# First attention: operands of 96 rows, a first unit projected directly, value products in blocks of 256 columns, row copies spread over the units, loops written out

## The chip, the cores and the metric

The kernel runs on one core of a Trainium2 chip. The metric is the device time of one execution in microseconds (us), from the first to the last instruction with what lies around it. Engines are named as in the profile: PE (TensorE; PEld its weight loads), DVE (VectorE), ACT (ScalarE), POOL (GpSimd), SP (SyncE, which here issues DMAs).

## What is computed

A decoder of two layers on x of shape (2, 1024, 128), each layer an attention and a feed-forward part with a layer norm ahead and a residual behind. The change touches only the first attention:

```python
def _L0_attn_ref(x, Wq, Wk, Wv):          # x is layer-normed; NH = 16 heads, DK = DV = 8
    q = (x @ Wq.T).reshape(B, S, NH, DK).transpose(0, 2, 1, 3)
    k = x @ Wk.T                          # one key and one value head for all 16 query heads
    v = x @ Wv.T
    dist = jnp.einsum('bhqd,bkd->bhqk', q, k) / np.sqrt(DK)
    dist = jax.nn.softmax(dist, axis=-1)
    att = jnp.einsum('bhqk,bkd->bhqd', dist, v)
    return att.transpose(0, 2, 1, 3).reshape(B, S, 128)
```

Behind it follow a mixture of 8 experts, a second attention and a last feed-forward part, which both kernels do alike.

## The kernel before

The 2048 tokens are 4 chunks of 512; the 16 heads are 4 groups of 4. A **unit** is one group of one chunk: 16 units, and in each 8 key tiles of 128 keys (`kt`). Each float32 query or key is split into three bfloat16 parts (high, middle, low), and the nine products of parts are stacked along the contraction: 9 x 8 = 72 rows, then three mark rows that carry the negated maximum of the row, also in three parts. Keys are projected straight into the stacked layout (`k_op`). Queries are projected once per chunk, split by ACT (`split`), DVE (`take_q_high`) and POOL (`low`) into `q_parts`, and then copied by DMA, nine copies of 128 KB a chunk from SP (`copies`), into the rows of `arena` (`q_op`).

Each unit has, on PE:

- **maxima** (`maximum`, L360): 16 tiles (128 queries x 1024 keys of a head) in two halves of 512 columns each, into `pair_banks`; DVE reduces each (L594). They run more than a unit ahead of use.
- `negated` (L390): the 16 x 128 maxima, split by POOL (`parts`), are turned by PE, copied by ACT (L526, `neg_t`) and put into the mark rows by one DMA from SP (L727). The next unit's scores wait for it (`s_ndma`).
- **scores** (`scores`, L373): for each key tile and head one product 128 keys x 512 queries, into `banks[0]` and `banks[1]` in turn; ACT takes the exponential of each (L519) into `probs`. Scores of head 2 wait for the exponential of head 0, and so on.
- **values** (`values`, L380): for each key tile, one step late, four float32 products of 32 x 512, one per head, in four column strips of the array.
- `outputs` (L404): four transposes; DVE divides and adds to `x` (`add_result`, L608 to L614).

PE's order within a key tile is written out by hand:

```python
for h in range(HG):
    scores(u, kt, h, bt)
    for n in ((0, 1), (), (2,), (3,))[h]:
        part_of_maximum(kt, n)
    if h == 1:
        ...
                values(u, kt - 1, bt)
```

Ahead of unit 0 lie the norms and projections of all four chunks and 20 tiles of maxima (16 of unit 0, `EARLY` = 4 of unit 1). The first of them waits for the nine copies of chunk 0; SP issues the copies of chunks 0, 1 and 2, then the mark rows of unit 0, then the copies of chunk 3. Most units run in hardware loops (`Fori`). In the last unit there are no maxima left, and the layer norm of the next part is done between the key tiles (`NORM_TURNS`, `NORM_RSTDS`), while POOL splits the first two experts' weights, which SP loads behind the last mark rows.

Of the kernel before, what the change touches and what calls it, by code (L numbers as in the profile page):

```python
# [181 lines left out]
def build(nc, x_in, wq0, wk0, wv0, marks0, rw, rb, gate_w, up_w, down_w, wqk1, wv1, wo1, g1, wg2, wu2, wd2, out):  # L182
    ctx = ExitStack()
    with ctx:
# [3 lines left out]
        def sem(name):  # L188
# [7 lines left out]
            "parts": sb("parts", [P, 4, 3, CH], BF16),  # L196
# [9 lines left out]

        arena = sb("arena", [STACK, UNITS * HG * CH], BF16)
# [34 lines left out]
        def router_products(pe, tiles):  # L242
# [3 lines left out]
            for t in tiles:  # L246
# [4 lines left out]
        first_attention(nc, ctx, sb_first, sem, b, norms, norm_banks, banks, pair_banks, arena, split,  # L251
                        router_products, w_up, s_exp_w, s_gu, probs, work, ident16,
                        s_x, s_w0, x_dram, wq0, wk0, wv0, marks0,
# [9 lines left out]

        y_sb = sb("y_sb", [P, PAIRS + 1, SEQ])
# [7 lines left out]
def first_attention(nc, ctx, sb, sem, b, norms, norm_banks, banks, pair_banks, arena, split_ops, router_products, w_up,  # L272
                    s_exp_w, s_gu, probs, work, ident16,
                    s_x, s_w0, x_dram, wq0, wk0, wv0, marks0, later_loads):
# [3 lines left out]
    q_op = arena[:, :].rearrange("r (u h n) -> r u h n", u=UNITS, h=HG)  # L278
    q_rows = arena[:, :].rearrange("r (c m) -> r c m", c=CHUNKS)
    k_op = sb("k_op", [STACK, TOKENS], BF16)  # L280
    v_op = sb("v_op", [P, TILES, 32])
    wq_sb, wk_sb, wv_sb = sb("wq0_sb", [P, P]), sb("wk0_sb", [P, STACK]), sb("wv0_sb", [P, DH0])


    k_marks = sb("k_marks", [STACK, 3])
    q_parts = b["parts"]
    k_high, k_middle = (sb(f"k_{n}", [STACK, CH], BF16) for n in ("high", "middle"))
    q_rest = work[:, 0:CH]
    k_rest = work[0:STACK, CH:2 * CH]
    tops = sb("tops", [P, UNITS, TPC, HG])  # L290
    zero = sb("zero", [P, TPC, HG])
    neg, neg_rest = sb("neg", [P, TPC, HG]), sb("neg_rest", [P, TPC, HG])
    neg_parts = sb("neg_parts", [P, TPC, 3, HG], BF16)
    neg_t = sb("neg_t", [3 * HG, CH], BF16)
# [5 lines left out]
    s_zeroed, s_const = sem("s_zeroed"), sem("s_const")  # L300
    s_qproj, s_qhi, s_qrest, s_qmid, s_qlo = (sem(f"s_q_{n}") for n in ("proj", "hi", "rest", "mid", "lo"))
    s_kproj, s_khi, s_krest, s_kmid, s_k = (sem(f"s_k_{n}") for n in ("proj", "hi", "rest", "mid", "op"))
    s_copied = [sem("s_copied0"), sem("s_copied1")]
    COPIES = 16 * len(PRODUCTS0)
    s_vproj, s_v = sem("s_vproj"), sem("s_v")

    s_mx, s_red = sem("s_mx"), sem("s_red")  # L310
    s_neg, s_nhi, s_nrest, s_nmid, s_nparts = (sem(f"s_n_{n}") for n in ("neg", "hi", "rest", "mid", "parts"))
# [4 lines left out]


    with nc.Block() as block:
        MAXES = TPC * HG


        PROJECT_K, PROJECT_Q = 3, 6


        NORM_TURNS, NORM_RSTDS = (3, 4, 6), (1, 2, 5)
        K_HIGH, Q_HIGH, K_MIDDLE = 5, 9, 11
        EARLY = 4
        EXPS = HG * KT

        def score_bank(u, h):  # L330

            if isinstance(u, int) and u == UNITS - 1 and h >= 2:
                return pair_banks[h - 2][:, 1, :]
            return banks[h % 2][:, :]

        @block.tensor
        def _(pe):
            def project_k(c):

                pe.wait_ge(norm.done, c + 1)  # L340
                if c:
                    pe.wait_ge(s_krest, c)
                nc.tensor.matmul(banks[3][0:STACK, :], wk_sb[:], xnT[:, CH * c:CH * (c + 1)],
                                 start=True, stop=True).then_inc(s_kproj, 1)

            def project_q_v(c):
                if c:
                    pe.wait_ge(s_qrest, c)
# [35 lines left out]
            def negated(u):  # L384

                pe.wait_ge(s_nparts, u + 1)
                if not (isinstance(u, int) and u <= 1):
                    pe.wait_ge(s_added, u - 1)
# [1125 lines left out]
```

## Time and profile before

| | |
|---|---|
| median of 3 runs | 1083.3 us (1082.77 to 1083.42) |
| the profiled execution | 1080.6 us; span of its instructions 1078.6 us |
| PE busy | 975.4 us, 90% of the span |
| DVE, ACT, POOL busy | 666.3, 596.6, 93.8 us |
| mean granted clock of TensorE | 0.94 |

Busy shares are averages over stages. A busy PE is not PE at its peak: the end of a matmul is modelled, so the pace is read from the starts of successive rows. "[3.01 <-DMA ...]" at the end of a row of the timeline is the idle time of that engine just before it and what ended it.

### The profile page before, as it was taken

The page shows a single profiled execution, that of the slowest core. Times are in us where ns is not written, and L with a number is a line of the kernel's source. Part 1 is how long each engine was busy: PE and PEld are TensorE (multiplying, and loading weights), DVE is VectorE, ACT ScalarE, POOL GpSimd, SP SyncE. Part 2 cuts the span into 40 slices and gives each one's busy share as a digit, 9 for nine tenths or more (in the row PEclk, how much of TensorE's full clock was granted, in tenths as well). Part 3 has the DMA queues.
Part 4 walks back from the last instruction along what each step waited for, and adds up shares of the span by engine and source line. Part 5 has one row for each costly group of instructions (what it writes and reads, how often), then busy time and mean ns, then how long its engine had stood idle before and what let it go on. Part 6 is the DMA issues. An engine that isn't in the chain of part 4 may idle for free. (4 is left out here: it accounts for less than half of the span.)

```text
span 1078.6 us, 17107 instructions
## 1 busy us (share of the span) xinstructions
PE 975.4 (90%) x5144; PEld 434.2 (40%) x5144; DVE 666.3 (62%) x1146; ACT 596.6 (55%) x1016; POOL 93.8 (9%) x147
## 2 busy tenths in 40 slices
PE   3459999999999999978999995799899899989998
PEld 2202222222222222226888882233233363333386
DVE  6467787777878778665655573355456456545533
ACT  3116777777777777773222233467567527656631
POOL 5100000000000000030131302000000000000000
PEclk9658999999999999988999995799899899989999
DMA  2553000000000000012010107523242222400001
GB/s 57 61 65 38 1 0 0 0 1 2 1 1 0 1 0 1 2 30 67 16 29 15 29 1 87 65 32 45 33 49 32 32 32 33 55 7 0 0 1 40
DMA packets 31412, 25.91 MB, mean 24 GB/s; under 512 B 3536, under 2 KB 31120, under 8 KB 31376
## 3 DMA queue, kind: packets, MB, share of 16 engines
q1 hardware_dynamic: 31376, 25.44, 16.2%
q8 instruction: 22, 0.36, 0.1%
q14 instruction: 14, 0.11, 0.1%
HBM read 6.88 MB, written 1.05 MB: 7 GB/s over the span
## 5 line engine op out<-in xcount | busy, mean ns | idle before, releaser
L594 DVE TENSOR_REDUCE tops<-pair 128x1024 f32 (+1 forms) x256 | 303.8, 1220 | 80.5 <-PE pair L360 79.6
L519 ACT ACTIVATE probs<-bank 128x512 f32<-128x512 f32 x496 | 277.0, 596 | 101.3 <-PE bank L373 96.3
L1225 ACT ACTIVATE probs<-pair 128x1024 f32<-128x1024 f32 x192 | 151.2, 812 | 107.3 <-PE pair L1105 106.8
L373 PE MATMUL bank<-arena,k_op 96*128 (+1 forms) x496 | 191.5, 390 | 12.5 <-DMA arena<-neg_t 6.8
L360 PE MATMUL pair<-k_op,arena 96*128 96x512 bf16 x512 | 179.7, 397 | 20.2 <-DVE tops L594 10.4
L1121 PE MATMUL bank<-probs,v_sb 128*64 128x512 f32 (+3 forms) x768 | 169.5, 522 | 0.0
L380 PE MATMUL bank<-probs,v_op 128*32 128x512 f32 x1024 | 138.2, 612 | 3.6 <-ACT probs L519 2.4
L373 PEld LDWEIGHTS bank<-arena,k_op 96*128 96x128 bf16 x496 | 48.1, 97 | 193.0 <-ACT probs L519 144.2
L1317 DVE TENSOR_SCALAR probs<-probs 128x1024 f32<-128x1024 f32 (+3 forms) x160 | 86.4, 540 | 39.3 <-ACT probs L1225 37.7
L1105 PE MATMUL pair<-arena 96*128 (+4 forms) x384 | 98.6, 340 | 6.9 <-DMA arena<-parts 6.4
L798 PE MATMUL pair<-x_parts,w_parts 128*128 128x512 f32 x384 | 98.8, 407 | 4.1 <-DVE work L881 2.5
L853 ACT ACTIVATE work<-pair 128x512 f32<-128x512 f32 x64 | 38.1, 598 | 104.9 <-PE pair L798 104.9
L1312 DVE SCALAR_TENSOR_TENSOR probs<-probs,w_down 128x256 f32<-128x256 f32 x128 | 53.9, 421 | 60.2 <-ACT probs L1225 58.1
L798 PEld LDWEIGHTS pair<-x_parts,w_parts 128*128 128x128 f32 x384 | 71.2, 192 | 18.6 <-DVE work L881 2.9
L360 PEld LDWEIGHTS pair<-k_op,arena 96*128 (+1 forms) x512 | 45.6, 100 | 63.9 <-DVE tops L594 22.4
L881 DVE TENSOR_TENSOR work<-work,pair 128x512 f32<-128x512 f32 x64 | 43.6, 685 | 41.3 <-ACT work L853 41.3
L1105 PEld LDWEIGHTS pair<-arena 96*128 (+1 forms) x384 | 29.2, 100 | 97.5 <-issue 82.3
L1121 PEld LDWEIGHTS bank<-probs,v_sb 128*64 128x64 f32 x768 | 38.9, 137 | 63.8 <-issue 45.5
L809 PEld LDWEIGHTS bank<-w_down,work 128*128 128x128 f32 x512 | 62.1, 192 | 2.8 <-issue 0.4
L809 PE MATMUL bank<-w_down,work 128*128 128x128 f32 x512 | 62.3, 275 | 0.0
L1094 PE MATMUL bank<-wv_sb,xnT 128*128 (+1 forms) x256 | 41.8, 312 | 19.3 <-DMA arena<-parts 18.0
L1094 PEld LDWEIGHTS bank<-wv_sb,xnT 128*128 128x128 f32 x256 | 35.5, 214 | 38.7 <-issue 32.0
(139 smaller groups left out, 743.4 us busy)
## 6 DMA issues: line engine op xcount, KB each, us to landing
arena<-parts SPq DMA_DIRECT2D x132, 128.0 KB, 4.6
x<-x_in SPq DMA_DIRECT2D x4, 256.0 KB, 3.2
w_up<-gate_w SPq DMA_DIRECT2D x8, 128.0 KB, 2.0
w_up<-up_w SPq DMA_DIRECT2D x8, 128.0 KB, 2.2
w_down<-down_w SPq DMA_DIRECT2D x8, 128.0 KB, 2.2
out<-x SPq DMA_DIRECT2D x4, 256.0 KB, 2.3
w_down<-wqk SPq DMA_DIRECT2D x12, 64.0 KB, 4.6
wv_sb<-wv SPq DMA_DIRECT2D x1, 512.0 KB, 3.9
```

What stands on the lines that cost most here:

```text
L360: mm = nc.tensor.matmul(pair_banks[i % 2][:, half, :], q_op[:, u, h, P * t:P * (t + 1)], k_op[:, bt * SEQ + half * CH:bt * SEQ + (half + 1 ...
L373: nc.tensor.matmul(score_bank(u, h), k_op[:, bt * SEQ + P * kt:bt * SEQ + P * (kt + 1)], q_op[:, u, h, :], start=True, stop=True).then_inc ...
L380: mm = nc.tensor.matmul(banks[2][32 * h:32 * h + 32, :], v_op[:, bt * KT + kt, :], probs[:, 2 * (kt % 2) + h // 2, h % 2, :], start=(kt == ...
L519: nc.scalar.activation(probs[:, 2 * (kt % 2) + h // 2, h % 2, :], score_bank(u, h), ACT.Exp, scale=SCALE0).then_inc(s_exp, 1)
L594: nc.vector.tensor_reduce(tops[:, u, i // HG, i % HG:i % HG + 1], pair_banks[i % 2][:, :, :], axis=AX.XY, op=ALU.max).then_inc(s_red, 1)
L798: mm = nc.tensor.matmul(pair_banks[f][:, m, :], split.w[:, slot, wp, DFF0 * m + P * f:DFF0 * m + P * (f + 1)], split.x[:, xp, CH * c:CH * ...
L809: mm = nc.tensor.matmul(banks[c % 2][:, P * t:P * (t + 1)], hidden[:, c % 2, f, P * t:P * (t + 1)], w_down[:, slot, f, :], start=(f == 0), ...
L1094: mm = nc.tensor.matmul(banks[2][:, P * k:P * (k + 1)], xnT[:, col:col + P], wv_sb[:, bass.ds((g - PAIRS * bt) * P, P)], start=True, stop= ...
L1105: mm = nc.tensor.matmul(pair_banks[i % 2][:, h, q0:CH], qk_op[:, 1, head, P * kt:P * (kt + 1)], qk_op[:, 0, head, CH * c + q0:CH * (c + 1) ...
L1121: mm = nc.tensor.matmul(banks[c][DV1 * h:DV1 * (h + 1), q0:CH], v_sb[:, kt, DV1 * h:DV1 * (h + 1)], probs[:, i % 4, h, q0:CH], start=(kt = ...
L1225: nc.scalar.activation(probs[:, i % 4, :, q0:CH], pair_banks[i % 2][:, :, q0:CH], ACT.Square, bias=1.0, scale=0.25).then_inc(s_square, 1)
L1317: mm = nc.vector.tensor_scalar(tile[:, :, q0:CH], tile[:, :, q0:CH], 1.0, None, ALU.add)
```

## The change

Six products of parts instead of nine, each stacked twice (12 x 8 = 96 rows; the exponential's scale is halved), with the three mark rows at rows 96 to 98. Unit 0 has query operands of its own (`q_first`), projected straight into the stacked layout with weights that are stacked on the host (one projection per head), so that it needs no copies. The copies of chunk 0 (12 of 128 KB) are issued half by SP, half by ACT; those of the other chunks by SP in lots of 7 and 5 during units 0 to 9. Of the norms and projections only those of chunks 0 and 1 (keys, values) and of chunk 0 (queries) stay ahead of unit 0; the rest (`MIDDLE`, `NORM_UNIT`) is done once per unit in units 0 to 7. Values come in two blocks of 256 columns per key tile, and maxima, scores and values alternate evenly. `EARLY` is 8. The POOL memset of the arena's spare rows and DVE's negation of the maxima are gone. The experts' weights are loaded three units earlier. All units are written out instead of looped. The arena of the second attention is allocated later. Cut to its core:

```diff
+HEAD_TILES = 1
+ROWS, SLOTS = P // HEAD_TILES, HG // HEAD_TILES
+HALF_CH = CH // 2
 STACK = 96
 SCALE0 = float(1.0 / np.sqrt(DH0))
-PRODUCTS0 = [(n // 3, n % 3) for n in range(9)]
+PRODUCTS0 = [(0, 0), (0, 1), (1, 0), (0, 2), (2, 0), (1, 1), (0, 0), (0, 1), (1, 0), (0, 2), (2, 0), (1, 1)]
+COPIES0 = 2
 MROW = DH0 * len(PRODUCTS0)
+MARKS = 3
+KROWS = MROW + MARKS
...
+    EARLY = 8
...
+    NORM_UNIT = {0: 2, 1: 3}
+    MIDDLE = {0: ("query", 1), 1: ("turn", 2), 2: ("turn", 3), 3: ("query", 2), 4: ("key", 2), 5: ("key", 3),
+              6: ("value", 1), 7: ("query", 3)}
+    COPY_UNIT = {1: 1, 4: 2, 8: 3}
...
+            def values(u, kt, half):
                 pe.wait_ge(s_exp, u * EXPS + HG * (kt + 1))
+                tile = (u // (UNITS // 2)) * KT + kt
+                cols = slice(HALF_CH * half, HALF_CH * (half + 1))
                 for h in range(HG):
-                    mm = nc.tensor.matmul(banks[2][32 * h:32 * h + 32, :], v_op[:, bt * KT + kt, :],
-                                          probs[:, 2 * (kt % 2) + h // 2, h % 2, :], start=(kt == 0), stop=(kt == KT - 1))
-                mm.then_inc(s_pv, 1)
+                    mm = nc.tensor.matmul(banks[2][32 * h:32 * h + 32, cols], v_op[:, tile, :],
+                                          probs[:, 2 * (kt % 2) + h // 2, h % 2, cols],
+                                          start=(kt == 0 and half == 0), stop=(kt == KT - 1 and half == 1))
...
                 for kt in range(KT):
                     if kt == 0:
-                        pe.wait_ge(s_ndma, 16 * (u + 1))
-                    for h in range(HG):
-                        scores(u, kt, h, bt)
-                        for n in ((0, 1), (), (2,), (3,))[h]:
-                            part_of_maximum(kt, n)
-                        if h == 1:
-                            if kt:
-                                if kt == 1 and not first:
-                                    pe.wait_ge(s_pvcopy, u)
-                                values(u, kt - 1, bt)
-                            elif not first:
-                                values(u - 1, KT - 1, last_bt)
-                    if kt == 2 and not first:
+                        pe.wait_ge(s_ndma, NDMA * (u + 1))
+                    scores(u, kt, 0)
+                    part_of_maximum(kt, 0)
+                    scores(u, kt, 1)
+                    part_of_maximum(kt, 1)
+                    part_of_values(kt, 0)
+                    scores(u, kt, 2)
+                    part_of_maximum(kt, 2)
+                    scores(u, kt, 3)
+                    part_of_maximum(kt, 3)
+                    part_of_values(kt, 1)
+                    if kt == 1 and u:
                         outputs(u - 1)
-                    if kt == 6 and bt_1 is not None:
+                    if kt == 3 and u in MIDDLE:
+                        if u:
+                            pe.wait_ge(s_ratio, u)
+                        perform(MIDDLE[u])
+                    if kt == 5 and not last:
+                        if u in MIDDLE:
+                            consumed(MIDDLE[u])
+                        elif u:
+                            pe.wait_ge(s_ratio, u)
                         negated(u + 1)
...
+            pe.wait_ge(s_w0, 80)
+            project_k(0, banks[3])
+            project_first(0, banks[2])
+            project_k(1, banks[0])
+            project_first(1, banks[1])
+            pe.wait_ge(s_krest, 1)
+            project_first(2, banks[3])
+            pe.wait_ge(s_krest, 2)
+            project_first(3, banks[0])
+            pe.wait_ge(s_frest, 1)
+            project_q(0, banks[2])
+            pe.wait_ge(s_frest, 2)
+            project_v(0, banks[1])
+            for n in range(MAXES + 2):
+                for half in range(2):
+                    maximum(n, half)
+            pe.wait_ge(s_frest, SLOTS)
             negated(0)
...
+            for u in range(UNITS):
+                unit(u)
+            for half in range(2):
+                values(UNITS - 1, KT - 1, half)
...
+            act.wait_ge(s_qlo, 1)
+            for r, n in SETS[1::2]:
+                first = ROWS * r + DH0 * n
+                act.dma_start(q_op[first:first + DH0, 0:GROUPS, :, :].rearrange("d u s n -> d (u s n)"),
+                              q_parts[ROWS * r:ROWS * (r + 1), 0, PRODUCTS0[n][0], :]).then_inc(s_copied[0], 16)
             negated(0)
-            unit(0, first=True)
...
+            def rest_first(s, bank):
+                dve.wait_ge(s_fhi, s + 1)
+                nc.vector.scalar_tensor_tensor(out=first_rest[s], in0=first_high[:, s, :], scalar=marks[:, 3:4],
+                                               in1=bank[:, :], op0=ALU.mult, op1=ALU.add).then_inc(s_frest, 1)
+            def operand_first(s):
+                dve.wait_ge(s_fmid, s + 1)
+                nc.vector.scalar_tensor_tensor(out=q_first[:, s, :], in0=first_middle[:, s, :], scalar=marks[:, 4:5],
+                                               in1=first_rest[s], op0=ALU.mult, op1=ALU.add).then_inc(s_first, 1)
...
+                    n = MAXES * (u + 1) + EARLY + k
+                    if n < UNITS * MAXES:
+                        reduce(n)
+                    if k == 1 and u in NORM_UNIT:
+                        dve.wait_ge(s_x[NORM_UNIT[u]], 16)
+                        norm.statistics(dve, NORM_UNIT[u])
+                    if k == 5 and u:
+                        add_result(u - 1)
+                    if k == 7 and u in NORM_UNIT:
+                        norm.normalise(dve, NORM_UNIT[u])
+                    if k == 10 and u in MIDDLE:
+                        name, c = MIDDLE[u]
+                        if name == "query":
...
-                nc.gpsimd.memset(q_rows[64:STACK, c, :].bitcast(F32), 0.0).then_inc(s_zeroed, 1)
...
+            copies(0, SETS[0::2])
             rows(0)
+            some = 3 * len(SETS) // 5
+            for u in range(1, UNITS):
                 rows(u)
+                if u in COPY_UNIT:
+                    copies(COPY_UNIT[u], SETS[:some])
+                elif u - 1 in COPY_UNIT:
+                    copies(COPY_UNIT[u - 1], SETS[some:])
+                if u == UNITS - 4:
+                    for dst, src, signal in later_loads:
+                        sp.dma_start(dst, src).then_inc(signal, 16)
```

How PE's order moves in the steady stage. L373 and L403 are scores, L360 and L389 maxima, L380 and L412 values; `arena` and `q_op` hold the query operand, `pair` and `bank` are PSUM. On PE, one key tile of unit 0 before:

```order
L373 MATMUL bank<-arena,k_op 128x512
L360 MATMUL pair<-k_op,arena 128x512 x2
L373 MATMUL bank<-arena,k_op 128x512
L380 MATMUL bank<-probs,v_op 32x512 x4
L373 MATMUL bank<-arena,k_op 128x512
L360 MATMUL pair<-k_op,arena 128x512
L373 MATMUL bank<-arena,k_op 128x512
L360 MATMUL pair<-k_op,arena 128x512
```

On PE, one key tile of unit 1 of the change, ending with the four transposes of `outputs` (L455):

```order
L403 MATMUL bank<-q_op,k_op 128x512
L389 MATMUL pair<-k_op,q_op 128x512
L403 MATMUL bank<-q_op,k_op 128x512
L389 MATMUL pair<-k_op,q_op 128x512
L412 MATMUL bank<-probs,v_op 32x256 x4
L403 MATMUL bank<-q_op,k_op 128x512
L389 MATMUL pair<-k_op,q_op 128x512
L403 MATMUL bank<-q_op,k_op 128x512
L389 MATMUL pair<-k_op,q_op 128x512
L412 MATMUL bank<-probs,v_op 32x256 x4
L455 MATMUL bank<-ident,work 128x128 x4
```

The one block of values per key tile has become two half as wide, one between the scores of heads 1 and 2 and one behind those of head 3.

On PE, from the projections to unit 0, before (L343 keys, L349 queries, L351 values):

```order
L114 MATMUL bank<-ident,xn 128x128 x8
L343 MATMUL bank<-xnT,wk_sb 96x512
L349 MATMUL bank<-xnT,wq_sb 128x512
L351 MATMUL bank<-wv_sb,xnT 128x8 x4
L360 MATMUL pair<-k_op,arena 128x512 x6
L343 MATMUL bank<-xnT,wk_sb 96x512
L360 MATMUL pair<-k_op,arena 128x512 x6
L349 MATMUL bank<-xnT,wq_sb 128x512
L351 MATMUL bank<-wv_sb,xnT 128x8 x4
L360 MATMUL pair<-k_op,arena 128x512 x28
L390 MATMUL bank<-ident,neg_parts 12x128 x4
```

And of the change (L363 projects the queries of unit 0, one head each):

```order
L120 MATMUL bank<-ident,xn 128x128 x8
L359 MATMUL bank<-xnT,wk_sb 128x512
L363 MATMUL bank<-xnT,wq_first_sb 128x512
L359 MATMUL bank<-xnT,wk_sb 128x512
L363 MATMUL bank<-xnT,wq_first_sb 128x512 x3
L367 MATMUL bank<-xnT,wq_sb 128x512
L374 MATMUL bank<-wv_sb,xnT 128x8 x8
L389 MATMUL pair<-k_op,q_first 128x512 x32
L389 MATMUL pair<-k_op,q_op 128x512 x4
L444 MATMUL bank<-ident,neg_parts 12x128 x4
L389 MATMUL pair<-k_op,q_op 128x512 x12
```

The 16 tiles of unit 0 now read `q_first`; the first matmul that needs a copied row is the one behind those 32, and `negated` stands two tiles behind it.

## Rows read from the trace of the kernel before

**Rows 1.** The page, part 1: busy us, share of the span, instructions.

```profile
PE 975.4 (90%) x5144; PEld 434.2 (40%) x5144; DVE 666.3 (62%) x1146; ACT 596.6 (55%) x1016; POOL 93.8 (9%) x147
```

**Rows 2.** Stages (--windows): length, busy (instructions) by engine, clock, DMA share, GB/s.

```profile
0.00:43.70 43.70, 14.69 (x52) 8.62 (x52) 20.66 (x55) 11.21 (x25) 18.06 (x18) 0.80 0.38 58
43.70:78.80 35.10, 21.52 (x56) 5.25 (x56) 26.60 (x26) 4.87 (x10) 3.18 (x6) 0.60 0.53 64
...
106.40:457.30 350.90, 343.33 (x1896) 97.69 (x1896) 275.01 (x285) 261.60 (x477) 12.34 (x56) 1.00 0.00 1
457.30:490.10 32.80, 25.40 (x148) 9.60 (x148) 19.31 (x51) 21.07 (x46) 9.70 (x8) 0.90 0.09 25
```

**Rows 3.** Timeline ahead of unit 0: start, length, engine, line, work.

```profile
5.60 4.20 DVE L91 TENSOR_SCALAR xn<-x,mv,rstd 128x128 f32<-128x128 f32 x4 [0.78 <-ACT rstd L104]
...
20.52 39.48 SPq L723 DMA_DIRECT2D arena<-parts  x26
...
43.76 1.87 PE L360 MATMUL pair<-k_op,arena 96*128 96x512 bf16 x4 [9.44 <-DMA arena<-parts]
...
75.25 0.59 PE L390 MATMUL bank<-ident,neg_parts 128*12 128x128 bf16 x4
...
76.49 0.82 SPq L727 DMA_DIRECT2D arena<-neg_t  x1
...
78.85 0.61 PE L373 MATMUL bank<-arena,k_op 96*128 96x512 bf16 x1 [3.01 <-DMA arena<-neg_t]
```

**Rows 4.** DMA queue from 22 to 43 us: packets, MB, share of 16 engines.

```profile
q1 hardware_dynamic: 1350, 1.30, 56.5%
```

**Rows 5.** Groups by form ahead of unit 0: count, busy, mean ns, idle before.

```profile
L594 DVE TENSOR_REDUCE tops<-pair 128x1 f32<-128x1024 f32 x20 | 23.5, 1215 | 1.3 <-PE pair L360 1.3
...
L572 DVE SCALAR_TENSOR_TENSOR work<-k_high,k_marks,bank 96x512 f32<-96x512 bf16 x4 | 3.0, 740 | 6.3 <-ACT k_high L498 6.3
```

**Rows 6.** Timeline of PE over one key tile of unit 0, clock granted in full.

```profile
98.83 0.39 PE L373 MATMUL bank<-arena,k_op 96*128 96x512 bf16 x1
...
99.49 0.38 PE L360 MATMUL pair<-k_op,arena 96*128 96x512 bf16 x1
99.91 0.39 PE L373 MATMUL bank<-arena,k_op 96*128 96x512 bf16 x1
...
100.57 0.38 PE L373 MATMUL bank<-arena,k_op 96*128 96x512 bf16 x1
100.88 1.06 PE L380 MATMUL bank<-probs,v_op 128*32 128x512 f32 x8
101.88 0.39 PE L373 MATMUL bank<-arena,k_op 96*128 96x512 bf16 x1
```

**Rows 7.** Timeline of ACT and PEld over the same key tile.

```profile
99.26 2.32 ACT L519 ACTIVATE probs<-bank 128x512 f32<-128x512 f32 x4 [0.72 <-PE bank L373]
...
100.88 0.16 PEld L380 LDWEIGHTS bank<-probs,v_op 128*32 128x32 f32 x8 [0.39 <-issue]
```

**Rows 8.** Timeline of PE where `negated` (unit 0) and `outputs` (unit 1) stand.

```profile
102.84 0.39 PE L390 MATMUL bank<-ident,neg_parts 128*12 128x128 bf16 x4
103.17 0.39 PE L373 MATMUL bank<-arena,k_op 96*128 96x512 bf16 x1
...
140.57 0.60 PE L404 MATMUL bank<-ident,work 128*128 128x128 f32 x4
141.01 0.38 PE L373 MATMUL bank<-arena,k_op 96*128 x1
```

**Rows 9.** Timeline: the norm in the last unit, POOL beside it, a norm alone.

```profile
464.00 4.42 DVE L91 TENSOR_SCALAR xn<-x,mv,rstd 128x128 f32<-128x128 f32 x4 [10.15 <-ACT rstd L104]
464.59 1.27 POOL L176 TENSOR_TENSOR w_parts<-w_scaled,w_excess 128x512 fp32r<-128x512 f32 x1
...
468.47 0.33 PE L114 MATMUL pair<-ident,xn 128*128 128x128 f32 x1 [0.45 <-DVE xn L91]
...
490.28 1.11 DVE L91 TENSOR_SCALAR xn<-x,mv,rstd 128x128 f32<-128x128 f32 x4 [0.98 <-PEq L318]
```

More of the change, by code:

```diff
@@ L355, in maximum, with project_first @@
[L355 to L361 removed]
+            def project_first(s, bank):
+                nc.tensor.matmul(bank[:, :], wq_first[:, s, :], xnT[:, 0:CH], start=True, stop=True).then_inc(s_fproj, 1)
@@ new lines, in project_q, with project_v @@
+            def project_q(c, bank):
+                pe.wait_ge(norm.done, c + 1)
+                nc.tensor.matmul(bank[:, :], wq_sb[:], xnT[:, CH * c:CH * (c + 1)],
+                                 start=True, stop=True).then_inc(s_qproj, 1)
+            def project_v(bt, bank):
+                pe.wait_ge(norm.done, 2 * bt + 2)
+                for k in range(KT):
+                    t = KT * bt + k
+                    mm = nc.tensor.matmul(bank[:, DH0 * k:DH0 * (k + 1)], xnT[:, P * t:P * (t + 1)], wv_sb[:], start=True, stop=True)
+                mm.then_inc(s_vproj, 1)
@@ L535, in unit, with perform_second @@
+            def perform_second(task):
+                name, n = task
+                if name == "query":
+                    middle_q(n)
+                elif name == "key":
+                    middle_k(n)
+            def unit(u):
+                last = u == UNITS - 1
                 for kt in range(KT):
                     exponentials(u, kt)
-                    if kt == 0 and not first:
+                    if kt == 0 and u:
                         result(u - 1)
+                    if kt == 2 and u in NORM_UNIT:
+                        norm.scalar_rstd(act, NORM_UNIT[u])
+                    if kt == 4 and u in MIDDLE:
+                        perform(MIDDLE[u])
@@ L700, in _ @@
             nc.gpsimd.memset(v_op[:, :, DH0:DH0 + 1], 1.0).then_inc(s_const, 1)
+            nc.gpsimd.memset(b["one"][:], 1.0)
             pool.wait_ge(s_const, 6)
-            zeros(0)
-            zeros(1)
-            zeros(2)
             low(0)
-            low(1)
-            zeros(3)
-            low(2)
-            low(3)
             parts(0)
-            with pool.Fori(1, UNITS) as u:
-                parts(u)
+            for u in range(UNITS - 1):
+                parts(u + 1)
+                if u in MIDDLE and MIDDLE[u][0] == "query":
+                    low(MIDDLE[u][1])
             for e in range(2):
```

496 lines of the change are left out of this document (260 added, 236 removed).

## The prediction

> **What bounds the kernel now.** I read the page first: PE is busy for 90% of the span, no other engine above 62% [rows 1]. Then the stages: from 106.4 to 457.3 us (14 of the 16 units of the first attention, 25.06 us each) PE is busy for 343 of 351 us at the full clock (2.4 GHz), DVE for 78%, ACT for 75%; ahead of unit 0 lie 78.8 us in which PE does little (14.7 us of 43.7) and copies move at about 60 GB/s; the last unit and its tail take 32.8 us [rows 2]. Everything behind 490.1 us is outside the change, so three places are left.
>
> *Ahead of unit 0.* The first matmul of the maxima starts at 43.76, freed by the copies of chunk 0, whose first was issued at 20.52: 23.2 us for nine, with nine more queued behind them, 2.6 us each [rows 3]. Some 35 us later, at the clock's lower level for most of the time [rows 2], unit 0 starts at 78.85, 3.6 us behind `negated` at 75.25, by way of ACT's copy and the DMA of the mark rows [rows 3].
>
> *A key tile.* The starts of PE's rows give its pace [rows 6]: 98.83 to 101.88 is 3.05 us. Scores and maxima start 0.22 us apart (98.83 to 99.49 and 99.91 to 100.57 are three each). Between 99.49 and 99.91 lie 0.42: 0.20 of it is a wait for the exponential of head 2. From 100.57 to 100.88 lie 0.31, so changing over to the four strips costs 0.09. The values take 1.00 us: four passes of 512 columns at 2.4 GHz are 0.85, and 0.15 is changeover. ACT works 2.32 us of the 3.05 and idles 0.72 while PE is in the values [rows 7]: PE and ACT stop each other once per tile.
>
> *The last unit.* The norm of 4 tiles takes DVE 4.42 us beside POOL's splitting of weights, and PE's transposes wait for it until 468.47 [rows 9]. At 5.60, beside POOL's memset, the same work took 4.20 [rows 3]; alone, at 490.28, it takes 1.11 [rows 9].
>
> **The change, part by part.**
>
> *Start of unit 0.* The first copy at 20.52 followed a split of some 3.5 us (steps of 0.7 on DVE and ACT and POOL's low part), so that split began near 17. Without memsets the norms of two chunks are shorter by 3 us each at most (4.20 against 1.11), and their statistics come together; I take the split to begin near 11 to 12. DVE then has, up to the step `rest_q`, 4 steps for keys, 8 for the first queries, 1 for chunk 0's queries (0.74 each) and 2 reductions (1.22 each) [rows 5]: 12 us, and about 1 for waits, so near 24.5. Middle and low parts take ACT and POOL about 2 us more; copies start near 26.6, 6 us later than before. The maxima of unit 0 need none of them: 16 reductions run from 18 to 42, well under cover. The 17th needs all twelve copies. Half are issued by ACT; does that help? The queue used 56.5% of 16 engines [rows 4], as eight full engines would, for rows that go to 8 partitions. No row shows two queues at once, so I bound a copy: 1.1 us (the queues add up) to 2.6 [rows 3]; I take 2.3, as 1.30 MB in 21 us [rows 4] are ten copies at 2.1 and the first needs its start. (The Trainium skill, DMA: Bandwidth & Descriptors, section "Issuing engines are not separate DMA queues", says that DMAs of all issuing engines run on the same 16 engines and that a second issuer saves only issue time; by it unit 0 starts at 64.5 as below, against it at 50, as below too. No run so far shows which.) Twelve end at 26.6 + 28 = near 55. Then come tiles 17 and 18 (two matmuls of 0.43 each at 1.2 GHz), `negated` and its 3.6 us; meanwhile 6 more tiles at DVE's 1.22 each. The last of them issues near 64, later than the mark rows (60.5), so unit 0 starts near 64.5: **-14.4** against 78.85. Bounds: 50 if copies do not bind (24 reductions in a row), 67 at 2.6 a copy.
>
> *Key tiles.* A block of 256 columns is 0.43 + 0.15, with 0.09 ahead. Half a tile becomes four matmuls (0.88), 0.09 and 0.57: 1.54; the tile 3.08. From the score of head 0 to that of head 2 ACT needs 0.43 (its start behind the matmul: 98.83 to 99.26 [rows 6, 7]), 0.60 (four in 2.32) and 0.05 of hand-over, 1.08 < 1.54, so the wait of 0.20 goes, and 0.24 of new changeover comes: **+0.03 a tile**. Bounds of a block: half of the whole with its changeover, 0.50, and the whole, 1.00; I take 0.57 because PE's rows separate stream and changeover.
>
> *Other things in a unit.* `outputs` takes 0.44 (140.57 to 141.01), `negated` 0.33 (102.84 to 103.17) [rows 8]; before, the wait covered part of both. A unit becomes 8 x 3.08 = 24.6, + 0.77, + 0.05 for its start (the mark rows: `negated` stands a key tile earlier on PE, but ACT copies it at the same place, behind the seventh tile's exponentials, and the 3 us from there to the next score end where the unit does) = 25.4, against 25.06. 14 units: **+4.5** (0 to +8 without a dearer block).
>
> *Work moved into units 0 to 7.* Per unit one projection or one transposition on PE: five projections of 0.95 (four passes of 512 columns, 0.85, and a changeover), two transposed chunks of 0.44 and 16 small value products of 0.11 (both as `outputs`): 7.4 us that lay in waiting time before [rows 8]. ACT does its second step right behind `negated`, 0.4 us more than its slack, five times; norms on DVE in units 0 and 1 add about 0.8. **+10.2**; bounds 7.4 and 14. The copies, at 2.3 each in lots of 7 (16 us) and 5 (12 us) begun behind the mark rows of two successive units, are hidden: the second lot ends near 9 us into unit 2, and PE first needs it at that unit's fifth tile, near 12.5. Without that cover PE would wait there in units 2, 6 and 10, and the next mark rows, behind the same queue, with it.
>
> *End.* Four tiles of maxima more lie ahead, so the last four key tiles of unit 14 have none, two before; there ACT's 2.32 [rows 7] sets the pace, and I take 2.45 instead of 3.08: 2.5, less 0.2 that was there already, **-2.3**. The weights are loaded three units earlier, so POOL splits them in unit 14, not beside the norm. That takes 3.3 us from the first four tiles and 1.6 from the next four; PE's waits go with them: **-4.5** (bounds 0 and -6).
>
> *Sum:* -14.4 + 4.5 + 10.2 - 2.3 - 4.5 = -6.5 against the profiled execution (span 1078.6, its own time 1080.6). The median of runs is 1083.3, so 1076.8, told as 1077.
>
> **Rivals.**
>
> *A. The forecast,* 1071 to 1082: 0.45.
>
> *B. The start gains its full worth.* If two queues carry more than one, or DVE is sooner with chunk 0, unit 0 starts at 50 to 57: another -8 to -14, 1063 to 1069. For it: 44% of engine time is free [rows 4]. Against: a copy's rate seems that of its eight engines. 0.2.
>
> *C. Short blocks are dearer than their columns: slower.* The place is the two value blocks per tile. What they cost beyond 0.57 is paid 16 times a unit, 15 units: from 0.03 us a block the 6.5 us are lost; 0.1 gives +24 and 1101, 0.06 gives 1091. As a mechanism: 16 short instructions (8 loads, 8 matmuls) must be fed in 0.43 us. For it: a tile's loads and matmuls rise from 32 to 48. Against: 8 loads lie within 0.16 us [rows 7], 0.02 each, and 16 such are 0.32. 0.22. (The Trainium skill, TensorE: Matmul & The Clock Gate, section "Back-to-back issue gap", has 62 ns per matmul as the floor while decoding is done in microcode. An estimate by it: eight matmuls take 0.50 instead of 0.43, +0.07 a block, 1094. What the trace shows of loads, 0.02 us each, speaks against it [rows 7].)
>
> *D. PE's pace improves more.* If the new changeovers overlap the stream, the tile falls to 2.84: 0.24 x 8 x 15 = 29 us less than in A, 1048. For it: only that ends are modelled. 0.08.
>
> *E. Nothing to be measured.* The moved work costs 14 and the start gains 14: 1083. 0.05.
>
> **How the numbers follow.** The time is A's. A and B reach from 1063 to 1082, C's nearer half to 1088: 1062 to 1088 leaves D and the far half of C out, 2 in 10. A's own range is 1071 to 1082. About 0.2% (2 us) is what a measurement of this kernel can tell from no change: faster is A (nearly all), B, D: 0.70; slower C and a little of E: 0.22; the same 0.08.
>
> **What the changed profile would show.** PE's first score near 64.5, with the 17th tile of maxima waiting for `s_copied` until near 55; were this wait absent, B. Key tiles of 3.08 us with no wait of PE for ACT and value blocks 0.57 us apart from the next score; 0.65 or more would be C, 0.50 D. Units of 25.4 us from 8 on and 26.7 in units 0 to 7. The norm in the last unit at 1.1 us for 4 tiles and no PE wait behind it. I would be wrong above all by the price of a value block, as it counts 240 times, and then by the copies' rate.

## The result and the profile after

The changed kernel takes 1055.2 us (median of 4 runs, 1054.9 to 1056.7) against 1083.3 for the kernel before: ratio 0.974, 95% interval 0.973 to 0.976. The forecast was 1077 with a range of 1062 to 1088: the sign was right, the size far too small. Its profiled execution has a span of 1053.6 us against 1078.6, so there are 25.0 us to explain where the sum gave 6.5.

First the busy shares, as in [rows 1]:

```profile
PE 984.8 (93%) x6176; PEld 451.1 (43%) x6176; DVE 663.6 (63%) x1138; ACT 592.8 (56%) x1022; POOL 80.9 (8%) x143
```

PE is busy 9 us longer in a span 25 us shorter: it waits less, it did not get less work. Then the stages, cut where the same work begins and ends (columns as in [rows 2]): up to the end of the copies of chunk 0, to unit 0, unit 0, units 8 to 13, unit 14, the last unit with its tail.

```profile
0.00:47.40 47.40, 26.36 (x70) 8.69 (x70) 32.04 (x53) 11.58 (x22) 3.72 (x17) 0.73 0.32 64
47.40:56.70 9.30, 8.28 (x21) 1.71 (x21) 7.97 (x7) 0.59 (x1) 0.00 (x0) 0.50 0.00 1
56.70:83.20 26.50, 26.27 (x183) 7.92 (x181) 22.65 (x31) 19.38 (x37) 2.24 (x5) 0.94 0.01 2
267.80:420.40 152.60, 152.60 (x1205) 49.44 (x1202) 121.05 (x115) 109.86 (x204) 5.68 (x24) 1.00 0.11 17
420.40:443.70 23.30, 22.69 (x188) 7.10 (x184) 12.27 (x20) 18.18 (x34) 8.76 (x11) 1.00 0.01 2
443.70:470.30 26.60, 24.07 (x220) 9.82 (x221) 14.60 (x52) 20.90 (x46) 2.08 (x9) 0.98 0.00 1
```

In units 8 to 13 PE does not wait at all; one takes 25.43 us. The part ahead of unit 0 fell from 78.9 to 56.7 us, and PE is still idle for 39% of it. Its end, from the timeline of PE and of SP (start, length, engine, line, work, idle time before it):

```profile
38.25 2.14 PE L389 MATMUL pair<-k_op,q_first 96*128 96x512 bf16 x4 [0.28 <-DVE tops L702]
47.47 1.89 PE L389 MATMUL pair<-k_op,q_op 96*128 96x512 bf16 x4 [7.08 <-DMA q_op<-q_parts]
49.29 0.59 PE L444 MATMUL bank<-ident,neg_parts 128*12 128x128 bf16 x4
...
54.75 2.14 PE L389 MATMUL pair<-k_op,q_op 96*128 96x512 bf16 x4 [0.28 <-DVE tops L702]
56.69 0.63 PE L403 MATMUL bank<-q_first,k_op 99*128 99x512 bf16 x1
```

```profile
26.86 4.84 SPq L828 DMA_DIRECT2D q_op<-q_parts  x6
50.53 0.79 SPq L836 DMA_DIRECT2D q_first<-neg_t  x1
```

The order is the one forecast (copies start at 26.9, the 17th tile of maxima waits for them, the last tile and not the mark rows sets unit 0). But twelve copies took 20.6 us (26.86 to 47.47), 1.7 each, where 2.3 was taken.

A key tile of a plain unit, counterpart of [rows 6]: one half of it and the start of the next.

```profile
296.34 0.39 PE L403 MATMUL bank<-q_op,k_op 99*128 99x512 bf16 x1
296.56 0.38 PE L389 MATMUL pair<-k_op,q_op 96*128 96x512 bf16 x1
296.79 0.38 PE L403 MATMUL bank<-q_op,k_op 99*128 99x512 bf16 x1
297.00 0.38 PE L389 MATMUL pair<-k_op,q_op 96*128 96x512 bf16 x1
297.31 0.64 PE L412 MATMUL bank<-probs,v_op 128*32 128x256 f32 x8
297.89 0.39 PE L403 MATMUL bank<-q_op,k_op 99*128 99x512 bf16 x1
```

From 296.34 to 297.89 is 1.55, the block 0.58, no wait: the 1.54 and 0.57 of the sum. The norm in the last unit, counterpart of [rows 9]:

```profile
449.50 1.11 DVE L97 TENSOR_SCALAR xn<-x,mv,rstd 128x128 f32<-128x128 f32 x4 [14.31 <-ACT rstd L110]
```

Last, what the sum held for untouched: from the experts' first matmul to the end. In four stretches that begin and end with the same work, before and then after:

```profile
490.30:510.00 19.70, 16.38 (x77) 13.35 (x78) 11.05 (x29) 6.79 (x10) 0.19 (x6) 0.83 0.29 91
510.00:640.00 130.00, 129.99 (x800) 115.32 (x799) 75.85 (x195) 34.01 (x57) 29.39 (x24) 1.00 0.06 19
640.00:700.00 60.00, 39.92 (x154) 18.70 (x152) 24.90 (x74) 24.37 (x42) 7.09 (x12) 0.69 0.61 67
700.00:1078.60 378.60, 357.01 (x1844) 158.64 (x1842) 194.73 (x417) 214.22 (x321) 12.78 (x11) 0.97 0.20 28
```

```profile
470.30:489.50 19.20, 17.18 (x77) 14.04 (x78) 11.04 (x29) 6.77 (x10) 0.12 (x5) 0.76 0.28 93
489.50:619.50 130.00, 129.86 (x799) 115.19 (x798) 75.92 (x195) 33.98 (x57) 29.40 (x24) 1.00 0.06 19
619.50:676.50 57.00, 37.03 (x154) 18.07 (x152) 24.93 (x74) 24.37 (x42) 7.10 (x12) 0.76 0.61 71
676.50:1053.60 377.10, 355.81 (x1844) 157.71 (x1842) 194.80 (x417) 214.22 (x321) 12.75 (x11) 0.98 0.20 28
```

DVE and ACT do the same work in the same time. Where the clock is 1.00 in both, nothing changes; 3.0 us go where it rises from 0.69 to 0.76, 1.5 where it rises from 0.97 to 0.98.

The 25.0 us by place (us; a term of the sum beside each):

| place | forecast | measured |
|---|---|---|
| start of unit 0 | -14.4 | -22.2 |
| units 0 to 13 | +4.5 and +10.2 | +9.8 (unit 0 -1.1) |
| unit 14 | -2.3 | -1.3 |
| last unit | -4.5 | -6.2 |
| its tail | 0 | -0.2 |
| experts to the end | 0 | -5.0 |

### The profile page after: what moved, and what is told of

It is laid out like the page before. It is cut to its first block and busy times, and to the rows that moved or that the text cites. A ratio compares the mean times of both kernels' runs of the same rounds, so it can differ in the third digit from the quotient of the medians.

```text
span 1053.6 us, 17687 instructions
## 1 busy us (share of the span) xinstructions
PE 984.8 (93%) x6176; PEld 451.1 (43%) x6176; DVE 663.6 (63%) x1138; ACT 592.8 (56%) x1022; POOL 80.9 (8%) x143
## 5 line engine op out<-in xcount | busy, mean ns | idle before, releaser
L702 DVE TENSOR_REDUCE tops<-pair 128x1 f32<-128x1024 f32 x256 | 310.7, 1223 | 84.0 <-PE pair L389 83.3
L584 ACT ACTIVATE probs<-bank 128x512 f32<-128x512 f32 x496 | 269.2, 594 | 110.9 <-PE bank L403 110.2
L389 PE MATMUL pair<-k_op,q_op 96*128 96x512 bf16 x480 | 185.2, 390 | 8.2 <-DMA q_op<-q_parts 7.1
L403 PE MATMUL bank<-q_op,k_op 99*128 99x512 bf16 x464 | 176.2, 384 | 0.6 <-DMA q_op<-neg_t 0.3
L412 PE MATMUL bank<-probs,v_op 128*32 128x256 f32 x2048 | 163.4, 391 | 0.9 <-ACT probs L584 0.5
L403 PEld LDWEIGHTS bank<-q_op,k_op 99*128 99x128 bf16 x464 | 44.7, 97 | 110.6 <-ACT probs L584 76.0
L412 PEld LDWEIGHTS bank<-probs,v_op 128*32 128x32 f32 x2048 | 40.4, 108 | 108.9 <-issue 94.5
L389 PEld LDWEIGHTS pair<-k_op,q_op 96*128 96x128 bf16 x480 | 46.9, 99 | 45.2 <-issue 10.0
```

The source lines that it names most:

```text
L389: mm = nc.tensor.matmul(pair_banks[n % 2][:, half, :], query_rows(u, h, MROW)[:, P * t:P * (t + 1)], k_op[row_tile(h, MROW), first_key:fir ...
L403: nc.tensor.matmul(score_bank(u, h), k_op[row_tile(h, KROWS), key:key + P], query_rows(u, h, KROWS), start=True, stop=True).then_inc(s_sc, 1)
L412: mm = nc.tensor.matmul(banks[2][32 * h:32 * h + 32, cols], v_op[:, tile, :], probs[:, 2 * (kt % 2) + h // 2, h % 2, cols], start=(kt == 0 ...
L584: nc.scalar.activation(probs[:, 2 * (kt % 2) + h // 2, h % 2, :], score_bank(u, h), ACT.Exp, scale=SCALE0 / COPIES0).then_inc(s_exp, 1)
L702: nc.vector.tensor_reduce(tops[:, u, t, h:h + 1], pair_banks[n % 2][:, :, :], axis=AX.XY, op=ALU.max).then_inc(s_red, 1)
```

## The experiments

The kernel before was run beside each (its medians lay at 1080.6 to 1082.7), so ratios compare better than times. "Unit 0" is the start of its first score, "behind" the time from the experts' first matmul to the end in the profile.

| kernel | time | ratio, 95% | unit 0 | plain unit | last unit | behind |
|---|---|---|---|---|---|---|
| before | 1083.3 | 1 | 78.9 | 25.1 | 27.6 | 588.2 |
| changed | 1055.2 | 0.973 to 0.976 | 56.7 | 25.43 | 21.4 | 583.3 |
| sp_only | 1063.5 | 0.980 to 0.985 | 63.4 | 25.43 | 21.4 | 585.0 |
| three_queues | 1056.1 | 0.974 to 0.979 | 54.5 | 25.43 | 21.4 | 585.0 |
| before_two | 1074.9 | 0.991 to 0.996 | 76.8 | 25.1 | 26.8 | 589.6 |
| whole_values | 1053.1 | 0.972 to 0.976 | 56.5 | 25.20 | 22.2 | 583.2 |
| mixed | 1051.0 | 0.968 to 0.975 | 56.1 | 25.19 | 21.4 | 585.9 |
| late_loads | 1064.4 | 0.982 to 0.986 | 55.6 | 25.43 | 27.9 | 585.8 |
| before_early | 1077.5 | 0.993 to 0.997 | 82.1 | 25.1 | 22.2 | 585.5 |
| old_places | 1057.6 | 0.975 to 0.980 | 58.9 | 25.43 | 21.4 | 583.2 |
| early4 | 1118.3 | 1.030 to 1.036 | 51.8 | 30.7 | 21.6 | 584.6 |
| before_again | 1082.0 | one run | 81.7 | 25.1 | 27.0 | 587.7 |
| after_again | 1055.7 | 0.975 to 0.981 | 56.7 | 25.43 | 21.4 | 583.3 |
| early_query | 1052.0 | one run | 52.2 | 25.43 | 21.4 | 584.0 |
| best | 1047.9 | 0.967 to 0.971 | 51.5 | 25.20 | 21.4 | 583.4 |
| best7 | 1044.1 | 0.963 to 0.970 | 50.2 | 25.19 | 21.4 | 583.8 |

**The copies.** *sp_only* takes ACT's six copies back to SP:

```diff
-            for r, n in SETS[1::2]:      # ACT
+            for r, n in []:
-            copies(0, SETS[0::2])        # SP
+            copies(0, SETS)
```

> The changed kernel, with all twelve copies of chunk 0 issued by SP and none by ACT. Theory (two issuing queues carry more than one): a copy takes 2.3 to 2.6 us again instead of 1.7, the twelve that begin at 26.9 end at 55 to 58, unit 0 starts at 64 to 67 instead of 56.7, and the time is 1063 to 1066. Rival (a copy is faster for another reason: no memset beside it, nothing queued behind it, other places of source and target): the 17th tile of maxima stays at 47.5, unit 0 at 56.7, and the time stays at 1055 within 1.

The 17th tile of maxima waits until 54.2 and unit 0 starts at 63.4, 6.7 later, though the first copy was issued 1.0 earlier, at 25.84:

```profile
25.84 9.42 SPq L828 DMA_DIRECT2D q_op<-q_parts  x12
54.21 1.89 PE L389 MATMUL pair<-k_op,q_op 96*128 96x512 bf16 x4 [14.85 <-DMA q_op<-q_parts]
```

The DMA queues while the copies run, first with SP alone (28 to 52 us), then in the changed kernel (28 to 46 us):

```profile
DMA packets 1519, 1.47 MB, mean 61 GB/s; under 512 B 88, under 2 KB 1519, under 8 KB 1519
q1 hardware_dynamic: 1519, 1.47, 57.2%
```

```profile
DMA packets 1632, 1.57 MB, mean 87 GB/s; under 512 B 96, under 2 KB 1632, under 8 KB 1632
q1 hardware_dynamic: 816, 0.79, 29.4%
q10 hardware_dynamic: 816, 0.79, 25.3%
```

61 GB/s became 87, at nearly the same busy share of the engines. So the second queue carries more: a copy of 131 KB costs 2.4 us from one queue (28.4 for twelve) and 1.7 from two. The 87 is a mean of two kinds of stretches. In the changed kernel from 30 to 32 us, where only SP's queue moves packets, and from 40 to 45, where both do:

```profile
DMA packets 125, 0.12 MB, mean 60 GB/s; under 512 B 8, under 2 KB 125, under 8 KB 125
q1 hardware_dynamic: 124, 0.12, 56.0%
q10 hardware_dynamic: 1, 0.00, 0.5%
```

```profile
DMA packets 588, 0.57 MB, mean 114 GB/s; under 512 B 32, under 2 KB 588, under 8 KB 588
q10 hardware_dynamic: 294, 0.28, 28.2%
q1 hardware_dynamic: 294, 0.28, 28.0%
```

Where both move packets, the rate is nearly double, as in the prediction's lower bound of 1.1 us a copy ("the queues add up"). Why one of them stands still for a part of the time stays open. *three_queues* gives four copies each to SP, ACT and GpSimd:

> The changed kernel, with the twelve copies of chunk 0 issued by SP, ACT and GpSimd, four each. With SP alone they moved at some 60 GB/s, with SP and ACT at 110. Theory one (the rates of queues add up as long as the 16 DMA engines have time left, and they are half idle): 150 GB/s or more, the twelve end at 40 to 43 instead of 47.5, the 17th tile of maxima does not wait, unit 0 starts at 52 to 54 instead of 56.7, the time is 1050 to 1052. Theory two (two queues already carry what these copies can take): unit 0 stays at 56.7 and the time at 1055. Theory three (GpSimd's queue is slow to issue): the copies end later than 47.5 and the time is 1056 to 1062.

(The 110 GB/s named there are those of the better stretches; the mean with two queues was 87.) The copies end at 45.2 and unit 0 starts at 54.5. That is 2.2 us, between the first two theories, and the time shows no gain: in the profile unit 0 lasts 0.6 longer and the part behind 1.7. *before_two* gives the kernel before the second queue alone (ACT issues 4 of chunk 0's 9 copies):

> The kernel before, with four of the nine copies of chunk 0 issued by ACT behind its split of chunk 0, and nothing else changed. Theory one (the second queue is worth as much here): the nine end at 34 to 37 instead of 43.8, unit 0 starts at 71 to 74 instead of 78.9, the time is 5 to 8 us shorter. Theory two (the 18 copies of chunks 1 and 2 that stand ahead of the first mark rows on SP's queue set the end instead): the maxima start 7 us earlier but unit 0 only 0 to 3 us, and the time is within 3 us of before.

Its first maxima start at 40.8 instead of 43.8, and unit 0 at 76.8 instead of 78.9. But in this profile the first copy is issued at 22.85, 2.3 later than in the kernel before; the first norm, beside POOL's memsets, lasts 7.50 instead of 4.20 [rows 3]:

```profile
5.77 7.50 DVE L91 TENSOR_SCALAR xn<-x,mv,rstd 128x128 f32<-128x128 f32 x4 [0.78 <-ACT rstd L104]
40.83 1.02 PE L360 MATMUL pair<-k_op,arena 96*128 96x512 bf16 x4 [0.33 <-DMA arena<-parts]
```

The edit need not be the cause: before_early, whose start is untouched, has the same late norm (7.47) and its first copy at 23.53. Counted from the first copy, the nine take 18.0 us here and 23.0 to 23.2 in before, before_again and before_early, and unit 0 comes 54.0 behind it instead of 58.3 to 60.4. The time is 7 us shorter (ratio 0.9934, interval 0.9911 to 0.9956: 5 to 10 us). So most of theory one came, though 18 more copies stand behind these nine on SP's queue; its 5 to 8 us at unit 0 came as 4.4 or more, and theory two's limit of 3 us in the time is passed.

**Value blocks.** *whole_values* has one block of 512 columns behind the score of head 1; *mixed* has it up to the fourth key tile of unit 14 and halves behind:

```diff
-                    part_of_values(kt, 0)
+                    part_of_values(kt, 0 if halved(u, kt) else None)   # None: all 512 columns
                     scores(u, kt, 2)
...
-                    part_of_values(kt, 1)
+                    if halved(u, kt):                # mixed: u == 15 or (u == 14 and kt >= 4)
+                        part_of_values(kt, 1)        # whole_values: never
```

> The changed kernel, with the values of a key tile in one block of 512 columns where the kernel before had it (behind the score of head 1), instead of two of 256. By the sum of the prediction a tile goes from 3.08 back to 3.05 and a plain unit from 25.43 to 25.06 to 25.1: 15 units give -5, 1050. Rival one (the halves are worth having once outputs and negated stand elsewhere, and PE and ACT stop each other again): the tile is 3.1 to 3.2 and the time 1057 to 1067. Rival two (the block's form makes no difference): 1055 within 1.

> The changed kernel, with whole value blocks of 512 columns up to the fourth key tile of unit 14, and halves of 256 in the last four tiles of unit 14 and in the last unit, where no maxima stand beside them. With whole blocks everywhere a plain unit took 25.20 instead of 25.43, but unit 14 24.4 instead of 23.4 and the last unit 22.2 instead of 21.4. Theory (each form is worth its gain where it stands): 14 units give -5.3 and the last two keep theirs, so the time is 1049 to 1050. Rival (the end loses what the middle gains, as with whole blocks everywhere): 1052 to 1053.

Halves cost 0.23 us in a plain unit (25.43 against 25.20), most of it in `outputs`, which then finds less waiting time to lie in (its tile takes 3.58 against 3.34); they win 1.0 in unit 14 and 0.8 in the last unit, where no maxima stand between the scores. *mixed* has both gains in its rows (unit 14 23.1, last 21.4). Its experts start 6.4 us earlier than the changed kernel's, of which 2.6 are lost behind. The wait of 0.20 for ACT comes back with whole blocks, but is no loss in a plain unit: a tile takes 3.05 with it and 3.09 with halves.

**The last unit.** *late_loads* puts the weight loads back behind the last mark rows; *before_early* moves them forward in the kernel before (three units ahead):

```diff
-            with sp.Fori(1, UNITS) as u:
+            with sp.Fori(1, UNITS - 3) as u:
                 rows(u)
-            sp.wait_ge(s_ndma, 16 * UNITS)
             for dst, src, signal in later_loads:
                 sp.dma_start(dst, src).then_inc(signal, 16)
+            with sp.Fori(UNITS - 3, UNITS) as u:
+                rows(u)
+            sp.wait_ge(s_ndma, 16 * UNITS)
```

> The changed kernel, with the loads of router and expert weights issued behind the last mark rows, as before the change, so that POOL splits the weights beside the norm in the last unit. Theory (the last unit's 6.2 us are that collision alone): 4 tiles of norm take 4.4 us on DVE instead of 1.1, PE waits for them, the last unit goes from 21.4 back to 27.6 and the time to 1061. Rival (a good part of the 6.2 is something else, as the maxima being done earlier): the last unit is 23 to 25, the time 1057 to 1059. Second rival: no difference, 1055.

> The kernel before, with one edit: the loads of router and expert weights stand three units earlier on SP's queue, so that POOL splits the weights ahead of the last unit. Theory one (the collision of POOL and DVE is the whole of it): the norm of 4 tiles takes DVE 1.1 us instead of 4.4, the last unit falls from 27.0 to 27.6 to 21.5 to 23, the time by 4.5 to 6. Theory two (it needs the value halves as well): the last unit is 24 or more, the time 2 to 3.5 us shorter. For the stretch behind the first attention: 587.5 to 589.6 if it follows from the form of the first attention, 583 to 586 if from how the last unit ends.

The loads alone give -5.4 (27.6 to 22.2) in the kernel before and cost +6.5 in the changed one; the halves add the 0.8 above. The row of DVE with POOL beside it, in late_loads, against 1.11 in the section above:

```profile
452.04 4.87 DVE L97 TENSOR_SCALAR xn<-x,mv,rstd 128x128 f32<-128x128 f32 x4 [14.21 <-ACT rstd L110]
```

late_loads ends 11.5 us later in its profile: 6.5 here, 2.5 behind the first attention, 3.7 in units 0 and 6 (where the granted clock is 0.50 until 64.4, and 0.66 from 231 to 236), less 1.1 at the start.

**Behind the first attention.** *old_places* holds the queries' operands and parts where the kernel before held them, shared with the second attention:

> The changed kernel, with the operands of the queries and their parts held where the kernel before held them, and shared with the second attention as there (same work, same order). The stretch behind the first attention became 5.0 us shorter with the change though none of its code was touched. Theory one (the second attention's copies run faster from and to their new places): most of the 5 us come back, 1058 to 1060, with the copies of the second attention slower. Theory two (the places don't matter, it is which stretches of the program meet the clock's lower level): the time stays at 1055 within 1.5.

583.2 behind: the places are not it. Its unit 0 starts 2.2 later, as its twelve copies take 23.4 us (26.20 to 49.63) instead of 20.6; whether the places do that stays open. Was the shorter time behind chance?

> The kernel before, once more, unchanged. In its first profile the stretch from the first matmul of the experts to the end took 588.2 us, in that of the changed kernel 583.3, with the same instructions. Theory one (the low-clock stretches fall by chance from one execution to the next): it takes 583 to 586 here. Theory two (they follow from what the kernel did before): 588 again within 0.5, with the low-clock stretches at the same distances.

> The changed kernel, once more, unchanged. Theory one (chance): the stretch from the experts' first matmul to the end takes another time than 583.3, up to 586 or 589. Theory two: 583.3 again within 0.5. By either, unit 0 starts at 55 to 57.5 and a plain unit takes 25.43.

587.7 and 583.3: in the two profiles of each kernel it repeats within 0.6, though the start of unit 0 differs by 2.8 between those of the kernel before. That does not rule chance out. The other executions of one unchanged kernel spread further: in after_again 1054.6 to 1055.8 us at a mean clock of 0.956 to 0.958, and 1060.4 at 0.948. Over all 16 profiles the same instructions take 583.2 to 589.6, and the more of PE's busy time falls at 1.2 GHz, the longer: 37.7 us of it in the changed kernel, 44.7 in the kernel before, 49.2 in before_two (589.6); the correlation is 0.85 (both worked out from the rows of PE's matmuls and the granted clock). The profile of before_two is also its slowest execution of five (1079.0, median 1074.9). With the end of before_early the old form comes to 585.5, so it is no property of the form alone. How much of the 5.0 us belongs to the change is not shown.

**How many tiles ahead.** *early4* sets the tiles of maxima ahead of unit 0 from 8 to 4:

> The changed kernel, with 4 instead of 8 tiles of maxima of unit 1 done ahead of unit 0, as before the change. Theory (unit 0 starts behind the last of these tiles, 4 tiles at 1.2 us later than the mark rows): unit 0 starts at 53 to 54 instead of 56.7, unit 14 loses its two short key tiles (+1.2), the last unit as it was: 1052 to 1054. Rival (the mark rows end there anyway, or the clock is at its lower level for longer): unit 0 gains less than 1.5 us and the time is 1055 to 1057.

Unit 0 starts at 51.8, 4.9 earlier, and then each unit from 0 to 14 costs 2.3 to 6.1 us more. PE's timeline shows it, in unit 0 and then in unit 9:

```profile
75.13 0.58 PE L444 MATMUL bank<-ident,neg_parts 128*12 128x128 bf16 x4 [2.37 <-POOL neg_parts L797]
...
344.55 0.58 PE L444 MATMUL bank<-ident,neg_parts 128*12 128x128 bf16 x4 [2.19 <-POOL neg_parts L797]
345.46 0.63 PE L389 MATMUL pair<-k_op,q_op 96*128 96x512 bf16 x1
346.88 1.08 PE L412 MATMUL bank<-probs,v_op 128*32 128x256 f32 x8
```

With 4 tiles the last maxima of the next unit are computed in the sixth key tile, at whose end `negated` needs them through DVE and POOL; PE waits. In most units the clock then falls too: the rows behind the wait last 0.63 and 1.08 where those of a plain unit above last 0.38 and 0.64, the granted clock is 0.50 from 344.3 to 351.1, and the tile behind takes 5.67 against 3.09. Of the 5.3 us of such a unit half is the tile with the wait and half the one behind it. With 8 they end two key tiles earlier. The number looked like part of the start; it belongs to `negated`'s new place.

**A faster version.** *early_query* projects and splits chunk 0's queries ahead of the first unit's third and fourth head; *best* adds the value blocks of mixed, and *best7* has 7 tiles ahead of unit 0:

```diff
             pe.wait_ge(s_krest, 1)
+            project_q(0, banks[3])
-            project_first(2, banks[3])
             pe.wait_ge(s_krest, 2)
+            project_first(2, banks[0])
...
-            copies(0, SETS[0::2])
+            copies(0, SETS[:8])          # ACT issues SETS[8:]
-    EARLY = 8
+    EARLY = 7                            # best7 only
```

> The changed kernel with the earlier projection and split of chunk 0's queries alone. Theory: copies start near 19, the 17th tile of maxima does not wait, unit 0 starts at 50 to 51.5 instead of 56.7. Rival (SP alone carries 60 GB/s until ACT joins, so the end of the copies moves little): the 17th tile still waits until 43 to 45 and unit 0 starts at 53 to 54.

> The changed kernel with two edits together: value blocks as in the mixed kernel (whole up to the fourth key tile of unit 14, halves behind it), and the projection and split of chunk 0's queries ahead of the third and fourth head of the first unit, so that its copies start earlier (SP issues 8 of the 12, ACT the last 4 behind its other steps). Theory: copies start near 19 instead of 26.9 and end at 36 to 40 instead of 47.5, the wait of 7 us at the 17th tile of maxima goes, DVE's 24 reductions in a row set the start, unit 0 starts at 50 to 51.5 instead of 56.7; with the 5.3 us of the value blocks 1043 to 1046. Rival (what the start gains comes back as a longer low clock in unit 0 and behind): unit 0 starts at 50 to 52 but is 1.5 to 3 us longer, 1047 to 1050.

> The kernel with both improvements (value blocks mixed, chunk 0's queries earlier), with 7 instead of 8 tiles of maxima of unit 1 ahead of unit 0. With 4 of them the transpositions of the maxima in the sixth key tile waited 2.1 us and more in every unit. Theory: 7 is still enough for DVE and POOL (the last reduction ends 1.2 us later), no wait arises, unit 0 starts 1.2 us earlier and unit 14 is 0.3 to 0.6 longer: 1 us less, not to be told from 0. Rival: a wait of 0.3 to 1 us per unit arises, 15 units, +5 to +15.

The copies of best start at 18.0, but they do not end at 36 to 40 as expected: PE waits for them until 42.3, still 2.1 us. ACT issues its four from 22.2 on, but up to 32 us only SP's queue moves packets, at 59 GB/s:

```profile
DMA packets 608, 0.58 MB, mean 59 GB/s; under 512 B 40, under 2 KB 608, under 8 KB 608
q1 hardware_dynamic: 608, 0.58, 57.1%
```

So it is SP's rate that counts again. (early_query's unit 0 at 52.2 lies between its two expectations for the same reason.) Unit 0 starts at 51.5, and at 50.2 with 7 tiles, which bring no wait. *best7* is 3.3% faster than the kernel before (interval 3.0 to 3.7%) and, by ratios, 0.8 to 1.1% faster than the changed kernel.

## Why the prediction was wrong

*Start of unit 0: mis-sized.* Every event came where the steps put it (queries split near 24.5, copies from 26.6, the 17th tile waiting, the last tile setting the end) but for one term, "I take 2.3" a copy. It was 1.7, inside the bounds 1.1 and 2.6; the copies ended 7.5 us sooner, and by the forecast's own chain unit 0 at 56.7 is rival B. With one queue alone (sp_only) a copy costs 2.4 and unit 0 starts at 63.4, against 64.5 forecast: the failed step is that a copy was priced as from one queue when two issue. The rule of the Trainium skill (DMA: Bandwidth & Descriptors, section "Issuing engines are not separate DMA queues"), that a second issuing engine saves only issue time, was right on one thing, the engines are shared (their busy share stayed at 57 and 55%), but its sum failed: 61 and 87 GB/s decide against it here. The 44% of idle engine time [rows 4] was the better sign; I gave it 0.2.

*Key tile: right.* 3.08 forecast, 3.09 measured; the wait went and the changeover came, 0.58 a block. Rivals C and D fell with it. The 62 ns a matmul of the Trainium skill (TensorE: Matmul & The Clock Gate, section "Back-to-back issue gap") would give an estimated 0.50 for eight and, with the changeover of 0.15, 0.65 a block; it took 0.58, so that rule did not bind here.

*Moved work: mis-sized.* +10.2 was taken and about +7.6 came (units 1 to 7 exceed 25.43 by 6.6 in all, unit 0 by 1.0 in its fourth tile): the lower bound of 7.4. The additions for ACT's second steps and for DVE's norms, 2.8 us, were for engines with slack and cost nothing.

*Unit 14 and the last unit.* Unit 14 gave -1.3, not -2.3. The four short tiles brought 2.1 against a plain unit, where 2.5 was taken; unit 14 before was already 0.5 shorter than a plain one (24.64 against 25.1), where 0.2 was taken; and it pays the 0.3 of the dearer key tiles too, which the sum counted for 14 units only. The last unit gave -6.2, not -4.5: the loads 5.4, as at the upper part of the bound, and the halves 0.8, which the sum did not have.

*"Everything behind 490.1 us is outside the change": wrong.* The instructions are outside it, their clock is not. 5.0 us lie there. In unit 0 the same happened: full clock came at 59.6, 2.9 us into the unit, where before it came 9 us into it, and the unit was 1.1 us shorter although it now holds a projection.

The misses (7.8 at the start, 5.0 behind, 2.6 in the moved work, 2.3 in unit 0's clock, 1.7 in the last unit) have one sign, and only unit 14 went 1.0 the other way. So the range, which allowed for the start alone on that side, ended 7 us too high. What decides the clock behind the first attention, and how much of those 5.0 us is chance, stays open; the places of the operands are not it.

## What to carry to other kernels

Read the busy share of the DMA engines beside the rate before judging a second issuing queue: at 57% and 61 GB/s it was worth a quarter of each copy's time, in the kernel before too (18.0 us for nine instead of 23), and most in the stretches where both queues moved packets. Measure such a gain from the first copy's issue, as the start of the copies itself moved by 3 us between profiles. A tuned number such as the tiles of work ahead belongs to the place of the step that consumes it; move both or neither. A wait of 2 us on PE can cost as much again by the clock behind it. Code that a change leaves alone still moves with the clock, by up to 6 us in 585 here, so an edit worth 2 us is judged by its own stage in the profile and not by the time alone.

## What the runs showed of the hardware

- One queue copying to 8 partitions moved 61 GB/s at 57% busy; two moved 87 at 55%, so packets took less engine time each when two queues fed them: 0.14 us where one moved (60 GB/s) and 0.08 where both did (114 GB/s), worked out from the rows of 30 to 32 and 40 to 45 us. In the second attention one queue copying to 16 partitions moves 124 GB/s (633 to 658 us of the changed kernel), somewhat more than the pair did where both moved.
- Normalising four tiles of 128x128 on DVE takes 1.11 us alone, 4.87 beside POOL's float32 operations, and 4.20 or 7.50 beside its memsets in two profiles with the same code there.
- PE waited 2.19 us in unit 9 of early4 and then ran at a granted clock of 0.50 for 6.8 us.
- The same instructions took 583.2 to 589.6 us, the longer the more of PE's busy time fell on the lower clock level; two profiles of one kernel agreed within 0.6, while whole executions of one kernel differed by up to 7.
